# Cross-attention scores in two blocks of four instead of three of three, three and two

## The diff under test

In each batch, TensorE's order changes from scores of three k, a sum, u, scores of three, a sum, u, scores of two, a sum, to scores of four k, a sum, u, a sum, scores of four, u, a sum. The turning of the probabilities of the pair before comes behind the first block, as it did. The other engines' programs are unchanged.

```diff
                     for b in range(HB):
-                        for i, blocks in enumerate((range(0, 3), range(3, 6), range(6, KD))):
-                            score(n, uses, b, blocks)
-                            if b == 0 and i == 0 and not first(pr):
-                                turn_p(n - 1, 1)
-                            mix_last(3 * b + i)
-                            if i < OJ:
-                                next_u(OJ * b + i)
+                        score(n, uses, b, range(0, KD // 2))
+                        if b == 0 and not first(pr):
+                            turn_p(n - 1, 1)
+                        mix_last(3 * b)
+                        next_u(OJ * b)
+                        mix_last(3 * b + 1)
+                        score(n, uses, b, range(KD // 2, KD))
+                        next_u(OJ * b + 1)
+                        mix_last(3 * b + 2)
                         turn_s(n, b)
                     next_g((0, 1))
                     mix_last(6)
```

## The program it belongs to

```python
# B = 4 batches, L = 512 rows, D = 1024; 32 heads of 128, 8 k/v heads, 64 context rows
q = (query @ Wq + bq).reshape(B, L, NKV, G, HDIM)
k_, v_ = jnp.split(kv @ Wkv + bkv, 2, axis=-1)
k = k_.reshape(B, Lk, NKV, HDIM)
v = v_.reshape(B, Lk, NKV, HDIM)
scores = jnp.einsum('blkgd,bmkd->bkglm', q, k) * scale
attn = jax.nn.softmax(scores, axis=-1)
o = jnp.einsum('bkglm,bmkd->blkgd', attn, v).reshape(B, L, NHEAD * HDIM)
return o @ Wo + bo
```

## Baseline

| what | value |
|---|---|
| median of three runs | 2242.57 us (2242.05 to 2242.99) |
| the profiled execution, its own time | 2244.41 us |
| its span in the trace | 2242.6 us |
| TensorE busy, granted clock | 2186.7 us (98%), 0.99 |
| VectorE busy | 1652.7 us (74%) |
| ScalarE busy | 1096.3 us (49%) |
| score matmuls, L1198 | 3 groups of 512, 389 to 396 ns each |
| sum matmuls, L1228 | 3 groups of 504, 391 to 409 ns each |
| casts of u, L1302 on ScalarE | 256 of 583 ns |
| subtractions of u, L1369 on VectorE | 256 of 689 ns |

### One profiled run, no edit

How to read it: one execution, slowest core, us unless ns; L and a number is a source line. 1 busy time by engine, 2 the same in 40 slices (tenths; PEclk the granted TensorE clock), 3 DMA queues, 4 the chain that set the end, 5 groups by cost and what they waited for, 6 DMA issues and landing times. The chain is left out here.

```text
span 2242.6 us, 39284 instructions
## 1 busy us (share of the span) xinstructions
PE 2186.7 (98%) x12424; PEld 1888.3 (84%) x12424; DVE 1652.7 (74%) x2955; ACT 1096.3 (49%) x2426; POOL 969.8 (43%) x1098
## 2 busy tenths in 40 slices
PE   8999999999999899999999999989999999999997
PEld 7888778888888788988888888878888888889997
DVE  5765499999999644547777777777778777876665
ACT  4211199999999300354444433444444444344342
POOL 4454278888888766312222222212222222232221
PEclk9999999999999999999999999999999999999998
DMA  5444245444444263731222212263112221221111
GB/s 195 146 140 127 95 123 147 120 109 109 110 112 102 95 237 147 260 121 71 75 75 75 75 56 75 75 223 115 61 70 75 75 75 60 80 104 65 75 66 47
DMA packets 132796, 239.06 MB, mean 107 GB/s; under 512 B 49409, under 2 KB 58625, under 8 KB 132737
## 3 DMA queue, kind: packets, MB, share of 16 engines
q1 hardware_dynamic: 126400, 215.22, 30.8%
q10 hardware_dynamic: 6336, 23.07, 2.6%
HBM read 164.82 MB, written 52.43 MB: 97 GB/s over the span
## 5 line engine op out<-in xcount | busy, mean ns | idle before, releaser
L674 POOL TENSOR_TENSOR probs<-probs,share 128x128 f32<-128x128 f32 (+3 forms) x512 | 355.1, 723 | 70.0 <-DVE share L632 70.0
L1394 DVE TENSOR_TENSOR acc<-o_ps,acc 128x512 f32<-128x512 f32 x504 | 334.3, 687 | 59.1 <-PE o_ps L1228 56.0
L1470 POOL TENSOR_TENSOR xp<-xp,xshare 128x512 f32<-128x512 f32 x64 | 66.9, 1045 | 676.2 <-DVE xshare L1383 676.2
L1302 ACT CAST uh<-gu_ps 64x512 fp32r<-64x512 f32 x256 | 149.2, 583 | 288.9 <-PE gu_ps L1188 285.7
L570 ACT ACTIVATE probs<-sc,low 128x128 f32<-128x128 f32 (+3 forms) x512 | 286.3, 606 | 0.0
L1369 DVE TENSOR_TENSOR ul<-gu_ps,uh 64x512 fp32r<-64x512 f32 x256 | 176.3, 689 | 69.7 <-ACT uh L1302 67.9
L636 DVE TENSOR_TENSOR pTl<-tp,pTh 128x512 fp32r<-128x512 f32 (+1 forms) x256 | 209.2, 817 | 8.4 <-ACT pTh L575 2.7
L1228 PE MATMUL o_ps<-uh,xpTh 128*128 128x512 f32 x504 | 205.9, 409 | 2.3 <-DVE acc L1394 2.3
L1198 PE MATMUL s_ps<-x1Th,gh 128*128 128x512 f32 x512 | 203.0, 396 | 2.3 <-DVE x1Tl L1400 2.3
L1198 PE MATMUL s_ps<-x1Th,gl 128*128 128x512 f32 x512 | 200.0, 391 | 0.0
L1198 PE MATMUL s_ps<-x1Tl,gh 128*128 128x512 f32 x512 | 199.4, 389 | 0.0
(11 more groups left out here) (230 smaller groups left out, 5491.8 us busy)
## 6 DMA issues: line engine op xcount, KB each, us to landing
wq_raw<-in_wqT_dram SPq DMA_DIRECT2D x32, 1024.0 KB, 4.9
xwo_raw<-in_xa_wo_dram SPq DMA_DIRECT2D x32, 1024.0 KB, 4.9
qT<-qs SPq DMA_DIRECT2D x384, 64.0 KB, 1.8
x_raw<-in_xT_dram SPq DMA_DIRECT2D x32, 256.0 KB, 3.1
qs<-qk_hi SPq DMA_DIRECT2D x32, 256.0 KB, 2.0
qs<-qk_lo SPq DMA_DIRECT2D x32, 256.0 KB, 2.0
rest<-both SPq DMA_DIRECT2D x64, 128.0 KB, 2.2
attended<-both SPq DMA_DIRECT2D x64, 128.0 KB, 2.3
```

The source lines that it names most:

```text
L674: nc.gpsimd.tensor_tensor(s, s, share[:, j, q:q + 1].to_broadcast([P, PW[q]]), ALU.mult).then_inc(shared, 1)
L1394: nc.vector.tensor_tensor(a, sum_bank(n, t, j), a, ALU.add).then_inc(added[j], 1)
```

## Forecast, written ahead of the run

It took TensorE alone to bound the cross-attention stage and summed 2242.6 + 49 (turnings) + 5 (first steps) + 12 (g matmuls) = 2308 us; it predicted 2307 us, between 2292 and 2321 in eight cases of ten.

## On the chip

The kernel now needs 3.6% more time.

The kernel takes 2323.14 us (2322.31 to 2323.86) against 2242.78 us for the kernel before on the same chip, a ratio of 1.0358 (95% interval 1.034 to 1.0375): 80.4 us slower, and 2 us above the range that was given.

A forecast was written before the change was run, and what follows sets the result against it.

The forecast's parts named there:

- TensorE is the bound, and every wait is paid.: Cross-attention stage: TensorE busy 300.00 of 300.00 us, so any wait is paid in full and reordering has none to remove.
- The turnings of the scores wait about 0.8 us twice a step, 49 us.: Turning of the scores: ScalarE's casts and copy take 2.40 us, only 1.59 us covered; 49 us in thirty steps.
- VectorE, which now subtracts this u just ahead of the third sum's addition, slips by 0.45 us, and the g matmuls pay some 0.4 us, 12 us.: Second batch's g matmuls: the maximum of the scores starts 0.45 us later; 12 us in thirty steps, part may hide.
- The first steps of the halves, which have no sums to cover anything, lose 1.4 us four times, 5 us.: The two first steps: no sum covers ScalarE's work there, about 1.4 us four times, 5 us more.
- The strongest way to the other side: Scores' copy covered by an overlapping cast, two fewer block changes per step gaining 0.02 us each: 2241 us; faster given 0.02.

## Afterwards

### Why the forecast had the cause right and the sum too small

The main cause of the 80 us is the place of the second u of each batch: the scores of a batch now end ahead of it, and ScalarE, which takes its work in order, casts this u (1.19 us) before it copies the scores (0.69 us) for which TensorE waits. Moving only this u, with the blocks of three, three and two kept, cost 71 us; putting only this u back in the changed kernel left 14 us.

- *TensorE is the bound, and every wait is paid.* Right. A step grew from 30.16 to 32.50 us, and its parts, read from the starts of TensorE's matmuls, add up to the 2.34 us (0.85 twice, 0.43 and 0.21).
- *The turnings of the scores wait about 0.8 us twice a step, 49 us.* Right: 0.85 us twice, 51 us in thirty steps. In one step of the kernel after, the copy starts at 1236.36, just as the two casts end (1235.15 + 1.19 = 1236.34), though the scores were complete before that u began; the turning starts 0.05 us after the copy's end, where 0.1 us had been estimated. With the copy ahead of the casts in ScalarE's program, TensorE's order unchanged, no turning waited any more. The Trainium skill states, in "PSUM — Partial Sum Buffer", section "Engine vs sequencer instructions", that the queues of ScalarE and VectorE are strict first-in-first-out; the trace agrees, by the 0.02 us between the casts' end and the copy.
- *VectorE, which now subtracts this u just ahead of the third sum's addition, slips by 0.45 us, and the g matmuls pay some 0.4 us, 12 us.* Right: the maximum of the scores starts 1.29 us after the turning, was 0.81, and the g matmuls lose 0.43 us, 12 us in 28 steps (the last step of a half has none). In the changed kernel, shortening the second batch's third addition from 1.29 to 0.36 us took this wait away and 19 us with it.
- *The first steps of the halves, which have no sums to cover anything, lose 1.4 us four times, 5 us.* The term came out at 8.0 us. The pauses themselves were near the forecast, 1.21 us longer each (2.38 us between starts, was 1.17), 4.8 us in all. But behind the first pause of each half the granted clock was about 0.5, and the turning and the twelve score matmuls there took 4.86 and 4.83 us instead of 3.26: 3.2 us that the forecast had not priced. With only the second u moved, the same shows between that kernel's own two first steps: the one whose scores ran at the lower clock took 29.16 us and the other 27.60, 1.56 us apart.
- *The second sum of the first batch* was not in the forecast. It went from the score blocks straight to the second u and did not ask what two sums with one u between them do. This sum waits for VectorE's addition of the first, 0.21 us a step, 6.3 us in thirty steps. With only the second u moved, where a block of scores lies between any two sums, the wait was not there.

So the step that failed is the list of what waits. It put the second sum at nothing without a reason, where the runs showed 6.3 us, and it priced the first steps at 5 us for the pauses alone, where they cost 8.0 us with the lower clock behind them. With the terms as measured the loss is 51 + 12 + 8.0 + 6.3 = 77.3 us, where 66 were forecast, of the 78.8 us by which the profiled span grew. Of the last 1.5 us nothing was shown; at the change of halves the turnings of x waited 3.0 us for their loads, were 1.2, which is near it in size.

*The strongest way to the other side*, that a cast would cover the copy and fewer changes of block would gain 0.02 us each, did not occur. The copy was not covered, and no run shows the 0.02 us: with blocks of four and the second u put back ahead of the second block, TensorE's matmuls still followed at 0.227 us across the changes of block, as in the kernel before, and no step was shorter.

### What to carry to other kernels

Where one engine is full and the others follow it in order, a reordering of its program is priced by what stands in the followers' queues ahead of the thing it waits for next. Count the matmuls that still cover that chain: here seven starts, 1.59 us, stood against 2.38 us from the second u's last matmul through two casts and the copy to the turning. Change the followers' order with it, and expect that the next chain then ends last: with ScalarE's copy put first, TensorE's order unchanged, the turnings' 51 us went, but the g matmuls' loss grew from 0.43 to 1.54 us a step, and of 80 us only 26 came back. Other work between two users of one buffer gives the engine that reads the buffer its time: check each pair of users that the new order brings closer, as it did the two sums here (0.21 us a step).

### What the runs showed of the hardware

After a pause of TensorE of 1.99 us the granted clock was 0.51 in the records, 1.2 instead of 2.4 GHz, and matmuls started 0.43 us apart instead of 0.23; after the pauses of 0.63 to 0.78 us in the steps of both kernels it stayed at 1.00. The pause and the first matmuls behind it in the first step after:

```profile
1000.48 1.10 PE L1207 MATMUL t_ps<-ident,xp 128*128 128x128 f32 x4 [1.99 <-ACT xp L1308]
1002.23 0.63 PE L1198 MATMUL s_ps<-x1Th,gl 128*128 128x512 f32 x1
1002.66 0.63 PE L1198 MATMUL s_ps<-x1Th,gh 128*128 128x512 f32 x1
1003.94 0.40 PE L1198 MATMUL s_ps<-x1Th,gh 128*128 128x512 f32 x1
1004.18 0.40 PE L1198 MATMUL s_ps<-x1Tl,gh 128*128 128x512 f32 x1
```

It does not follow every such pause. The second pause of the same step, as long, had none behind it:

```profile
1011.59 0.66 PE L1207 MATMUL t_ps<-ident,xp 128*128 128x128 f32 x4 [1.99 <-ACT xp L1308]
```

Of the four pauses of 1.98 or 1.99 us in each profiled execution, two were followed by the low clock in the kernel after, one where only the second u was moved, and three in the kernel after with the shortened addition: six of twelve. What decides it is not shown. The Trainium skill says in "TensorE: Matmul & The Clock Gate", Part 1, that the low clock is the resting state and that activity releases it; these rows agree, with 0.51 behind the pause and 1.00 from 1004 on.
